# Rebuilding the prologue of a fused cross-attention and feed-forward kernel: loads, the keys' path and PSUM homes

### What does this kernel compute?

```python
x = x + xattn(_layernorm(x), ctx)        # x: 4 x 1024 x 256, ctx: 4 x 154 x 256, 16 heads of 16
x = x + ffn(_layernorm(x))

def xattn(x1, x2):
    q, k, v = x1 @ Wq.T, x2 @ Wk.T, x2 @ Wv.T          # split into heads
    q = _layernorm(q, ln_g, ln_b) * SCALE              # over each head's 16 values
    k = _layernorm(k, ln_g, ln_b)
    attn = softmax(einsum('bhnd,bhmd->bhnm', q, k))
    return einsum('bhnm,bhmd->bhnd', attn, v) @ Wp.T + bp

def ffn(x):                                            # x_prev: x moved down one row
    xr, xk = (mu * x + (1 - mu) * x_prev for mu in (mu_r, mu_k))
    return sigmoid(xr @ W_r.T) * (square(relu(xk @ W_k.T)) @ W_v.T)
```

### What was edited?

- The loads: the second block of x is loaded once the context has landed, and the last weights (1 MB, WP to FV) are issued after the first normalisation.
- TensorE projects keys and values first, then transposes x into ps_a and projects the queries into ps_b; the first keys' transposes go to ps_a and ps_o in five parts, the last of which waits for its own signal.
- The first keys are scaled on VectorE in place of GpSimd; ScalarE copies their high parts, VectorE subtracts the low parts, two sets before and four after the queries' low part. The values are placed after the keys' scaling.
- ks and ksr are zeroed before the first statistics. The rows of ones of xq come by DMA in place of two memsets. GpSimd zeroes the second buffers of vm, vr and kr later, and issues four of the first block's transfers to xq.
- The score units of groups 0 and 1 wait for their own half of the stacked queries. The wait for the split weights moves to the first out projection; the weights' high copies come after the first maxima and the second block's normalisation.

The diff, cut to its core (lines of only "..." mark what is left out; it also has the new names of semaphores and, in the rounds, the same waits with new counts):

```diff
+        def stackings(t):
+
+            return 16 * (4 + 6 * t)
+
+        def key_bank(b, n):
+
+            if b > 0:
+                return ps_w[:, n % 2, :]
+            return ps_o[:, :] if n == 3 else ps_a[:, n % 4, :]
+
+        def key_parts():
+
+            kh = kf[:, :, :].rearrange("p a (h d) -> p (a h) d", d=D)
+            const = kc_sb[:, :].unsqueeze(2)
+            parts = []
+            for j in range(2):
+                parts.append((j, ks[:, :, j, :], *(ap[:, 0:H].rearrange("p (g j) n -> p g j n", j=2)[:, :, j, :]
+                                                   for ap in (kh, const))))
+            for k in range(4):
+                parts.append((k % 2, ksr[SLOT * k:SLOT * k + M1], *(
+                    ap[0:M1, H:2 * H].rearrange("p (a k) n -> p a k n", k=4)[:, :, k, :] for ap in (kh, const))))
+            return parts
...
+                wait(sp, xn1_ready, t - 1)
+                wait(sp, xb_ready, t - 1)
                 sp.dma_start(x_in[:, par], x_rows[t]).then_inc(x_landed[par], 16)
...
+                    if row == ROW_HI2 and t == 0:
+                        continue
...
-                                     src[32 * r:32 * r + 32, :, :]).then_inc(stacked, 16)
+                                     src[32 * r:32 * r + 32, :, :]).then_inc(stacked[r // 2], 16)
...
             def one_round(t, b, par, finish, prepare):
+                if prepare and par == 1:
+                    load_context(b)
+                place_maxima(t, par, 1)
                 if prepare:
                     load_x(t + 2, par)
-                    if par == 1:
-                        load_context(b)
...
-            for t in range(2):
-                load_x(t, t)
+            load_x(0, 0)
             sp.dma_start(aux_sb[:, :], aux).then_inc(aux_in, 16)
             sp.wait_ge(zeroed, 1)
             load_context(0)
+            sp.wait_ge(ones_made, 1)
+            for par in range(2):
+                sp.dma_start(xq[ROW_ONE:ROW_MAX, par].bitcast(F32),
+                             osb[0:2, :].unsqueeze(1).broadcast_to([2, G, T])).then_inc(ones_placed, 16)
+            sp.wait_ge(cx_in, 16)
+            load_x(1, 1)
             stack_queries(0, 0)
             place_maxima(0, 0, 0)
             rounds(one_round)
...
-            def transpose_tiles(src, hf, done):
+            def transpose_tiles(src, hf, done, home=ps_w):
 
                 for j in range(J):
-                    last = pe.transpose(ps_w[:, hf, P * j:P * j + P], src[:, j, P * hf:P * hf + P], ident)
+                    last = pe.transpose(home[:, hf, P * j:P * j + P], src[:, j, P * hf:P * hf + P], ident)
...
-                if first == 0:
-                    pe.wait_ge(ks_ready, b + 1)
                 for n in range(first, last + 1):
-                    free(n % 2)
+                    if n in (0, 4):
+                        pe.wait_ge(ks_ready, 2 * b + 1 + n // 4)
+                    if b > 0:
+                        free(n % 2)
+                    elif n == 4:
+                        pe.wait_ge(kt_copied, 1)
                     for h in range(4):
                         source = ks[:, 2 * n + h // 2, h % 2, :] if n < 4 else ksr[:, h, :]
-                        done = pe.transpose(ps_w[0:ROWS, n % 2, P * h:P * h + P], source, ident)
+                        done = pe.transpose(key_bank(b, n)[0:ROWS, P * h:P * h + P], source, ident)
                     done.then_inc(kt_ready, 1)
-                    reader[n % 2] = [(kt_copied, 5 * b + n + 1)]
+                    if b > 0:
+                        reader[n % 2] = [(kt_copied, 5 * b + n + 1)]
...
+                        if gr < 2:
+                            pe.wait_ge(stacked[gr], stackings(t))
+                            if t == 0:
+                                pe.wait_ge(stacked_pool[gr], 32)
                         if gr == 0:
-                            pe.wait_ge(stacked, 16 * 12 * (t + 1))
                             pe.wait_ge(kt_copied, 5 * (t // 2 + 1))
+                            if t == 0:
+                                pe.wait_ge(ones_placed, 32)
...
+                if t == 0 and hf == 0:
+                    pe.wait_ge(w_split, 2)
                 pe.wait_ge(ot_split, 2 * (t + 1))
...
-            pe.wait_ge(aux_in, 16)
-            x1_transposed(0)
             pe.wait_ge(centred, 1)
             keys(0)
+            pe.wait_ge(aux_in, 16)
+            pe.wait_ge(xn1_ready, 1)
+            for hf in range(2):
+                transpose_tiles(xn, hf, x1t_ready, home=ps_a)
             pe.wait_ge(centred, 2)
+            pe.wait_ge(x1t_copied, 2)
             for hf in range(2):
-                queries(0, hf)
+                project_rows(x1t, WQ, hf, q_ready, home=ps_b)
             q_transposed(0)
             keys_transposed(0, 0, 4)
             score_units(0, 0, 0, 0, 0, UNITS - 1)
             maxima_transposed(0)
-            pe.wait_ge(w_split, 2)
...
-                    nc.scalar.activation(x1t[:, hf, :], ps_w[:, hf, :], ACT.Copy).then_inc(x1t_copied, 1)
+                    nc.scalar.activation(x1t[:, hf, :], (ps_a if t == 0 else ps_w)[:, hf, :],
+                                         ACT.Copy).then_inc(x1t_copied, 1)
...
+                home = ps_b if t == 0 else ps_w
                 act.wait_ge(q_ready, 2 * t + hf + 1)
                 nc.scalar.activation(qn[:, 2 * hf:2 * hf + 2, :].rearrange("p j c -> p (j c)"),
-                                     ps_w[:, hf, :], ACT.Copy)
-                nc.scalar.activation(ql[:, hf, :], ps_w[:, hf, :], ACT.Square).then_inc(q_squared, 1)
+                                     home[:, hf, :], ACT.Copy)
...
 
                     wait(act, a_ready, EXPS * (2 * b - 2))
+                    if b == 1:
+                        act.wait_ge(late_zeroed, LATE_ZEROED)
...
+            def first_key_highs():
+
+                act.wait_ge(ks_zeroed, 2)
+                act.wait_ge(key_sums, 1)
+                for n, (j, place, key, const) in enumerate(key_parts()):
+                    for row in (ROW_HI + D * j, ROW_LO + D * j):
+                        nc.scalar.activation(place[:, :, row:row + D].bitcast(F32R), key, ACT.Copy)
+                    last = nc.scalar.activation(place[:, :, ROW_ONE:ROW_ONE + 1].bitcast(F32R), const, ACT.Copy)
+                    if n == 1:
+                        last.then_inc(key_highs, 1)
+                last.then_inc(key_highs, 1)
...
             act.dma_start(w[:, :, WQ, :], weights[:, :, WQ, :]).then_inc(wq_in, 16)
+            norm1(0, 0)
             act.dma_start(w[:, :, WV + 1:NW, :], weights[:, :, WV + 1:NW, :]).then_inc(w_rest_in, 16)
-            norm1(0, 0)
+            keys_copy(0)
             x1_copy(0)
-            keys_copy(0)
             for hf in range(2):
                 q_copy(0, hf)
+            first_key_highs()
             q_high(0)
+            keys_stacked(0, 0, 4)
+            maxima_copy(0)
+            norm1(1, 1)
             act.wait_ge(w_rest_in, 16)
             nc.scalar.activation(wp_high[:, :, :], w[:, :, WP, :], ACT.Copy).then_inc(w_high, 1)
             nc.scalar.activation(wv_high[:, :, :], w[:, :, FV, :], ACT.Copy).then_inc(w_high, 1)
-            keys_stacked(0, 0, 4)
...
+            def scale_first_keys():
+
+                steps = Steps(dve, key_products, 0)
+                g, bb = (aux_sb[:, a:a + D].unsqueeze(1).broadcast_to([P, 2 * H, D]) for a in (AUX_G, AUX_B))
+                gsc, bsc = (gs[:, n, :].unsqueeze(1).broadcast_to([P, 2 * H, D]) for n in range(2))
+                steps.then(dve.tensor_tensor(kh, kh, spread(qst[:, 2, QH:QH + KH], KH), ALU.mult))
+                steps.then(dve.tensor_tensor(kh, kh, g, ALU.mult))
+                steps.then(dve.tensor_tensor(kh, kh, bb, ALU.add))
+                steps.then(dve.tensor_tensor(kth, kh, bsc, ALU.mult))
+                dve.tensor_tensor(kh, kh, gsc, ALU.mult)
+                dve.tensor_reduce(kc_sb[:, :], kth, AX_X, ALU.add).then_inc(key_sums, 1)
+
+            def first_key_lows(first, last):
+
+                dve.wait_ge(key_sums, 1)
+                dve.wait_ge(key_highs, 1 + first // 2)
+                key_lows(first, last)
+
+            def key_lows(first, last):
+
+                for j, place, key, const in key_parts()[first:last + 1]:
                     high, low = ROW_HI + D * j, ROW_HI2 + D * j
                     dve.tensor_tensor(place[:, :, low:low + D].bitcast(F32R), key, place[:, :, high:high + D],
                                       ALU.subtract)
-                    last = dve.tensor_tensor(place[:, :, ROW_ONE + 1:ROW_ONE + 2].bitcast(F32R), const_,
+                    done = dve.tensor_tensor(place[:, :, ROW_ONE + 1:ROW_ONE + 2].bitcast(F32R), const,
                                              place[:, :, ROW_ONE:ROW_ONE + 1], ALU.subtract)
-                last.then_inc(ks_ready, 1)
+                done.then_inc(ks_ready, 1)
...
+            def stack_keys(b):
+
...
```

(136 more changed lines are left out.)

2 lines of the change are left out of this document (1 added, 1 removed).

### Where does the old version spend its time?

How to read it: one execution, slowest core, us unless ns; L and a number is a source line. 1 busy time by engine, 2 the same in 40 slices (tenths; PEclk the granted TensorE clock), 3 DMA queues, 4 the chain that set the end, 5 groups by cost and what they waited for, 6 DMA issues and landing times.

```text
span 518.5 us, 6374 instructions
## 1 busy us (share of the span) xinstructions
PE 417.6 (81%) x2096; PEld 268.0 (52%) x2096; DVE 335.7 (65%) x930; ACT 283.2 (55%) x529; POOL 127.6 (25%) x146
## 2 busy tenths in 40 slices
PE   1616787899679989997779999997899899889656
PEld 1313353456346756664356656574357656545524
DVE  5796356458975685659966685479845866752423
ACT  3214254437556496638556587457374776486143
POOL 6453000101731122204432303216221304102210
PEclk9956599799989999999989999999799999999858
DMA  7005105010500105200502032302302050100101
GB/s 251 1 10 111 43 1 123 4 53 3 123 3 31 55 13 112 96 3 1 123 1 84 2 81 44 96 2 53 72 1 83 3 124 3 42 3 2 42 0 40
DMA packets 16608, 25.11 MB, mean 48 GB/s; under 512 B 2240, under 2 KB 8768, under 8 KB 16576
## 3 DMA queue, kind: packets, MB, share of 16 engines
q1 hardware_dynamic: 14720, 19.20, 15.2%
q0 software_dynamic: 1040, 3.67, 2.1%
q10 hardware_dynamic: 816, 1.84, 0.9%
HBM read 7.40 MB, written 4.19 MB: 22 GB/s over the span
## 4 chain that ended last, share of the span: by engine, by line
PE 55%; DVE 22%; ACT 14%; DMA 3%; issue 2%; SPq 2%; POOL 0%; POOLq 0%; DVEq 0%; ACTq 0%
PE ps_w L276 8%; PE ps_b L347 7%; PE ps_o L383 5%; PE ps_o L380 4%; ACT e L618 4%; PE ps_a L368 4%; PE ps_w L418 4%; DVE nmax L885 3%; PE ps_w L285 3%; PE ps_w L269 3%; PE ps_w L316 3%; PE ps_w L287 3%; PE ps_w L286 3%; PE ps_w L331 3%; PE ps_a L372 2%
## 5 line engine op out<-in xcount | busy, mean ns | idle before, releaser
L885 DVE TENSOR_REDUCE nmax<-ps_b 128x2 f32<-128x308 f32 x256 | 110.4, 472 | 58.4 <-PE ps_b L347 54.6
L347 PE MATMUL ps_b<-kb,xq 98*128 98x308 f32 x256 | 83.7, 387 | 17.3 <-DVE nmax L885 12.8
L618 ACT ACTIVATE e<-ps_a 128x512 f32<-128x512 f32 x160 | 84.8, 613 | 20.1 <-PE ps_a L372 10.8
L347 PEld LDWEIGHTS ps_b<-kb,xq 98*128 98x128 f32 x256 | 47.2, 197 | 56.3 <-DVE nmax L885 38.1
L368 PE MATMUL ps_a<-xq,kb 102*128 102x512 f32 x128 | 47.4, 452 | 13.9 <-ACT e L618 10.2
L622 ACT ACTIVATE osb<-ps_o 128x512 f32<-128x512 f32 x32 | 19.1, 597 | 51.3 <-PE ps_o L383 51.3
L1084 POOL TENSOR_TENSOR nm<-mv,minus_one 128x4 f32<-128x4 f32 x17 | 3.3, 196 | 168.1 <-DVE mv L803 168.1
L1117 POOL TENSOR_TENSOR qh<-xd,ot 128x1024 fp32r<-128x1024 f32 x7 | 16.5, 2355 | 97.9 <-ACT ot L666 79.2
L901 DVE RECIPROCAL rl<-ps_o 128x16 f32<-128x16 f32 x32 | 8.2, 256 | 46.8 <-PE ps_o L391 46.8
L418 PE MATMUL ps_w<-xk,w 128*128 128x512 f32 x64 | 33.1, 645 | 6.2 <-DVE ql L835 3.2
L368 PEld LDWEIGHTS ps_a<-xq,kb 102*128 102x128 f32 x128 | 23.0, 193 | 28.2 <-ACT e L618 20.3
(11 more groups left out here) (135 smaller groups left out, 888.1 us busy)
## 6 DMA issues: line engine op xcount, KB each, us to landing
xq<-qh SPq DMA_DIRECT2D x64, 128.0 KB, 2.4
x_in<-x SPq DMA_DIRECT2D x9, 512.0 KB, 3.5
xq<-ql SPq DMA_DIRECT2D x32, 128.0 KB, 2.4
out<-rt POOLq DMA_DIRECT2D x7, 512.0 KB, 3.4
w<-weights ACTq DMA_DIRECT2D x1, 1024.0 KB, 9.7
xq<-ct SPq DMA_DIRECT2D x64, 8.0 KB
cx<-context SPq DMA_DIRECT2D x4, 154.0 KB, 3.5
w<-weights ACTq DMA_DIRECT2D x1, 512.0 KB, 5.2
```

The costliest lines, as they stand in the source:

```text
L347: pe.matmul(ps_b[:, u % 2, 0:2 * M].rearrange("p (a m) -> p a m", a=2), xq[0:ROW_MAX, par, g, P * j:P * j + P], kb[0:ROW_MAX, t // 2 % 2, ...
L618: nc.scalar.activation(e[:, n % 10, :], ps_a[:, n % 3, :], ACT.Exp).then_inc(e_ready, 1)
L885: dve.tensor_reduce(nmax[:, u // 2, 2 * (u % 2):2 * (u % 2) + 2], ps_b[:, u % 2, 0:2 * M].rearrange("p (a m) -> p a m", a=2), AX_X, ALU.ma ...
```

### How fast was the old version?

| | |
|---|---|
| time, median of 3 (lowest to highest) | 527.76 us (523.1 to 527.91) |
| the profiled execution: its time, its span | 520.33 us, 518.5 us |
| busy: PE, DVE, ACT, POOL | 417.6, 335.7, 283.2, 127.6 us |
| granted clock, 0 to 24 us / 24 to 34 / 34 to 42 / 42 to 47.4 | 1.00 / 0.72 / 0.50 / 0.67 |
| granted clock, 47.4 to 56.3 us / 56.3 to 75 | 0.59 / 0.83 |
| PE busy before 47.4 us | 16.5 us, of it nothing in 0 to 10.5 and 24 to 34 |
| longest waits of TensorE in 0 to 56 us | 10.7 us for the queries' scaling (L829), 10.5 us for aux |

### What was predicted before the run?

Until the first scores, one chain through loads, TensorE, ScalarE and above all VectorE was taken to bound the kernel. First scores 11.4 us earlier, less 1 us given back, made net 10.5 us: 517 us, range 511 to 523.

### What happened to the run time?

| | before | after |
|---|---|---|
| time, median of 5 (lowest to highest) | 524.75 us (522.05 to 527.91) | 505.94 us (503.34 to 506.85) |
| the profiled execution: its time, its span | 520.33, 518.5 us | 503.34, 501.5 us |
| first score product | 47.42 us | 39.31 us |

The account below looks back on a forecast made before the run.

Parts of the forecast that it names:

- Neither the rounds nor the tail are changed in substance: Rounds and tail after the first scores: claimed unchanged, so what the chain before them loses comes off the time.
- a first score at 36 us: End of the chain before the rounds: first score product claimed at about 36 us, 11.4 us earlier than 47.42 us.
- The terms up to VectorE's low part of the queries: Prologue: keys' projection from 8.2 to 13.0 us, keys' statistics done 17, queries' scaling 27.5, low part about 31 us.
- The term behind it: Low parts' transfers before first scores: 2.51 us to issue four, 2.4 us each to land, only the first half needed.
- The ten steps of the queries: Prologue on VectorE: 7.4 us before beside GpSimd's key scaling, claimed 0.2 us each with GpSimd quiet, 2.5 us.
- What was given back: First block, between first maxima and first exponentials: weight copies and next block's normalisation claimed to cost 1 us.
- The feared side: First rounds: GpSimd's late zeroing, transfers and weight split slow VectorE, holding the first out projection; 530 us, slower 0.03.

### Why was the prediction wrong?

Forecast were 10.5 us, 517 us in a range of 511 to 523; measured were 18.8 us, 505.94 us. The direction was right, the size was not. Some 3 us of the 11 us between the two times are no fault of the sum: it was taken off a median of 527.76 us from three executions, and the median of five was 524.75 us.

**The step that failed was "Neither the rounds nor the tail are changed in substance".** The change also splits the signal that VectorE gives when keys are stacked, for every context and not only the first. The transposes of the full key tiles now wait for the low parts of two of six sets only, those of the rest for all six. In the kernel before they waited for all, and among the later sets VectorE met GpSimd's subtraction of the activated feed-forward keys (2.34 us): its subtraction for the fourth set, 26 x 64 elements, took 2.30 us instead of 0.22 us, and TensorE waited 3.0 us for the last set. With the whole change the same subtraction still takes 2.3 us, but the transposes run under it.

This is the main cause of what was not forecast, and about half of the whole outcome. With the signals joined again, the changed kernel took 517.86 us, and its stretch from the last maxima of one context to the first of the next took 18.9 us at each of three new contexts, where the changed kernel takes 15.1 us: 11.5 us together. With the early signal alone, the kernel before took 516.58 us against 524.72 us, 1.78% by the ratio, where the rest of the change brought 1.48% and the whole 3.5%. With GpSimd's subtraction held back until the keys were stacked, and nothing else, the kernel before took 517.32 us against 525.93 us. And with the signals joined but GpSimd held, the changed kernel's stretch fell from 18.9 to 15.6 us. The early signal thus hides a collision of VectorE and GpSimd; it does not remove it.

In the two profiled executions the lead grew by 10.1 us in the rounds, and that sum agrees with this cause in part by luck. The signal accounts for 3.4 and 3.6 us of it, at two new contexts. At the third the kernel before had no collision, because its granted clock had fallen to 0.50 just ahead (368 to 373 us) and GpSimd came late; that fall itself cost 2.5 us there, and 0.6 us came from the stretch behind it.

**The stall costs more than its length.** 2.1 us on VectorE became 3.3 us of the stretch: 1.8 us of idle TensorE, and 1.5 us because the same 80 products ran at a mean granted clock of 0.91 and not 1.00.

**The prologue was mis-sized by the transfers.** Forecast was a first score at 36 us, 11.4 us earlier; it came at 39.31 us, 8.1 us earlier. The terms up to VectorE's low part of the queries were right: the keys' projection began at 8.19 us (8.2 forecast), the queries' scaling ended at 27.97 us (27.5), the queries' low part at 31.40 us (31). The term behind it was wrong. Issues of the low parts were taken at 2.51 us for four with 2.4 us each to land, from a trace in which one queue sent all twelve transfers over 8.2 us, the eight high ones while VectorE was still stacking keys (36.86 to 42.04 us). Now the eight high ones are issued from two queues within 3 us, and the low part is ready 0.7 us after the first of them: the four low issues took 4.20 us, and 3.9 us passed behind the second. The DMA engines move little more than they did: 95 to 99% busy at 210 to 240 GB/s from 33.4 us, and in the kernel before they were 95% busy at 207 GB/s in 39 to 42 us:

```profile
39.00:42.00 3.00, 0.00 (x0) 0.00 (x0) 2.89 (x9) 0.00 (x0) 0.97 (x1) 0.50 0.95 207
```

The Trainium skill, page "DMA: Bandwidth & Descriptors", section "Issuing engines are not separate DMA queues", says that transfers begun by different engines run on the same 16 DMA engines and interleave. The busy shares agree. Sending the transfers for the first half of the heads ahead of the others shortened the time from the first issue to the first score by 1.8 us; how much of the rest is sharing and how much landing time stays open.

**One term was right and worth nothing that could be measured.** The ten steps of the queries fell from 7.4 to 2.4 us once GpSimd no longer worked beside them, as forecast. But VectorE paid 4.2 us for the keys' scaling (17.62 to 21.82 us), and with the scaling alone put back on GpSimd the kernel took 506.39 us: with the keys first, only two steps collide, at 1.25 and 1.23 us. The longest of the steps before, 2.26 us, was not beside the scaling at all but beside GpSimd's preparation of the next x with its bias (start, busy us, kernel before):

```profile
29.07 2.34 POOL L1093 TENSOR_TENSOR xb<-x_in,aux_sb 128x1024 f32<-128x1024 f32 x1
29.23 2.26 DVE L785 TENSOR_TENSOR qst<-qst 128x64 f32<-128x64 f32 x1
```

The prologue's 8 us are then left to the earlier start (4.3 us at the keys' projection) and to the stacking, which stood between the queries' scaling and their low part, 34.11 to 41.93 us, and takes 27.97 to 31.40 us now. About 2 us of the stacking were the same kind of collision, with GpSimd's subtraction for the split weights, which the change moves behind the first maxima. These were read from the traces and not run apart (kernel before):

```profile
37.43 1.32 POOL L1167 TENSOR_TENSOR wp_low<-w,wp_high 128x512 fp32r<-128x512 f32 x1 [6.02 <-ACT wp_high L740]
37.54 1.29 DVE L875 TENSOR_TENSOR ksr<-kf,ksr 26x64 fp32r<-26x64 f32 x1
```

**What was given back** was small. The weights' copies and the second block's normalisation now stand between the first maxima and the first exponentials, and the next group's maxima came 13.0 us behind the first group's instead of 12.4 us, where 1 us was forecast. That these 0.6 us come from the change is not shown: in two more traces with the first block's work as before, the same distance was 13.3 and 14.0 us. The feared side, late zeroing and splitting on GpSimd beside the first rounds, did not appear: the lead was 7.8 us at the first maxima and 8.0 us at the last of the second block.

### What carries over to other kernels?

A diff's helper that is shared with the steady state is part of the steady state: follow each changed wait into every loop that uses it, and multiply by its count. When a short instruction has one instance ten times its usual length, look for the engine that runs beside it, and then either part the two or let the consumer start on what is already done; here each was worth some 8 us, and the second costs one semaphore increment. After a step is moved off one engine, cost it again by the overlap it has in the new order, not in the old. And when the sum of a gain over a trace fits one cause, check each of its parts: one of the three here had another.

### What did the runs show of the hardware?

- A VectorE subtraction that reads two tiles of SBUF took 2.30 us instead of 0.22 us beside a GpSimd subtraction of 2.34 us that had begun 0.12 us before it. They ended at 149.77 and 149.69 us, so VectorE's ended with GpSimd's; the reading that it stood still until then is drawn from these ends. In the run with the keys' scaling back on GpSimd, two steps of 64 columns took 1.25 and 1.23 us beside products of 1.26 us. The Trainium skill, page "SBUF — State Buffer", section "Who interferes with whom", states this: a VectorE instruction with two SBUF inputs contends with a GpSimd instruction that reads SBUF, the shared port pair is an exclusive lock, and the order of issue decides who blocks. The traces agree for the two-input instructions. The step of 1.25 us, a tensor_scalar, has one input; the same section counts tensor_scalar among the operations that can take the shared pair in a 2-port mode.
- With a wait of 3.0 us on TensorE a stretch of 18.9 us had a mean granted clock of 0.91, without the wait 1.00. The difference in the time of its 80 products was 1.5 us.
- One transfer of 128 KB took 2.4 us from issue to landing when a queue issued it every 0.65 us, and by the median 3.6 us (low parts) and 5.0 us (high parts) on the sync queue when two queues issued together, 4.2 us on GpSimd's, at 95 to 99% busy DMA engines from 33.4 us on.
